# First attention rebuilt as 32 units of four heads of one batch, with keys and queries made by rows in the unit

## Chip, cores, metric

One core of one Trainium2 chip. The metric is the device time of one execution in microseconds, the median of the runs; lower is better.

## The reference

```python
# eight layers on x (8 batches x 128 tokens x 256), ctx (8 x 128 x 128); the diff touches the first:
x = x + tanh(g_xattn[0]) * attention0(layernorm(x), ctx)
def attention0(h, ctx):                       # 16 heads of 128
    q = rmsnorm((h @ Wq).reshape(B, 128, 16, 128), gq)      # root mean square over a head's 128
    k = rmsnorm((ctx @ Wk).reshape(B, 128, 16, 128), gk)
    v = (ctx @ Wv).reshape(B, 128, 16, 128)
    s = einsum("bqhd,bkhd->bhqk", q, k) / sqrt(128)
    return einsum("bhqk,bkhd->bqhd", softmax(s), v).reshape(B, 128, 2048) @ Wo
# then: an FFN with 4-bit weights (256 -> 2048 -> 256), attention with 16 heads of 16,
# a product in 8 bits, masked attention, an FFN of 704, attention with 32 heads of 8,
# a mixture of 16 experts of 176 with a shared one
x = x + tanh(g_ffn[0]) * ffn0(layernorm(x))   # and so on
```

## The kernel before

All eight batches stay in SBUF, and every layer runs as two stages of four batches. In the first attention a stage makes all keys by rows (16 wide products), takes their norm on VectorE and scales them, most on GpSimd, and then loops over the 16 heads. A step of the loop makes one head's queries for four batches already transposed, in three fp32r products per half of the inner size, transposes the keys, gets the sum of squares of the queries by a product with ones, and does scores, softmax and values of earlier heads with a lag of one to four steps. Wv and Wo are multiplied with each other beforehand; a head's result stays in H until the loop is over, and the outputs of the stage are then added up in a block of 64 products. VectorE also unpacks the 4-bit weights of the FFN between its steps.

Of the kernel before, what the change touches and what calls it, by code (L numbers as in the profile page):

```python
# [172 lines left out]
def build(nc, dram, out):  # L173
    with ExitStack() as ctx:
# [19 lines left out]
        ones = sb("ones", [P, P])  # L194
# [24 lines left out]
        q_var = sb("q_var", [P, 2, CB])  # L219
# [129 lines left out]
        def split_x(n):  # L349
# [13 lines left out]
            "const", "x", "x1", "ctx", "rows", "wq0", "wk0", "wvo0", "fp4_0", "fp4_1", "fp4_2", "L1", "L1rows",  # L363
# [4 lines left out]
        ones_set, g_chain, ctxT_mm, ctxT_cp, trig_arg, trig_sin = (  # L368
            sem("ones_set"), sem("g_chain"), sem("ctxT_mm"), sem("ctxT_cp"), sem("trig_arg"), sem("trig_sin"))
# [8 lines left out]
        k_mm, k_sq, k_cp, k_red, k_rstd, k_scaled_v, k_scaled_g, kT_mm, kT_cp = (  # L378
            sem("k_mm"), sem("k_sq"), sem("k_cp"), sem("k_red"), sem("k_rstd"), sem("k_scaled_v"),
            sem("k_scaled_g"), sem("kT_mm"), sem("kT_cp"))  # L380

        q_mm, q_cp, q_sq, ss_mm, s_mm, nb, ex, rs, p_norm, pt_mm, pt_cp, ot_mm, ot_cp = (
            sem("q_mm"), sem("q_cp"), sem("q_sq"), sem("ss_mm"), sem("s_mm"), sem("nb"), sem("ex"), sem("rs"),
# [3 lines left out]
        mask_set, gqk_set, ss_read, q_root = sem("mask_set"), sem("gqk_set"), sem("ss_read"), sem("q_root")  # L387
# [28 lines left out]
        def turn_bank(n, f):  # L416

            if n in (5, 6, 13, 14):
                return 7
            if n == 3:  # L420
                return 4
            if n in (4, 12):
                return 4 + f
            if n == 11:
                return (0, 2)[f]
            if n in (9, 10):
                return 0
            return f if n < 11 else 4 + f
# [14 lines left out]
        WIDE_INDEX = {0: 0, 1: 1, 8: 2, 9: 3}  # L443
# [5 lines left out]
        def _(sp):  # L449
# [76 lines left out]
        def _(pe):  # L526
# [9 lines left out]
            def keys0(a, b):  # L536

                for g in range(4):
                    u = 4 * b + g
                    if u >= 2:  # L540
                        pe.wait_ge(k_cp, 16 * a + u - 1)
                    nc.tensor.matmul(bank[2 + u % 2][:, :], ctxT[:, CB * a + b, :], L0_wk[:, 512 * g:512 * g + 512],  # L542
                                     start=True, stop=True).then_inc(k_mm, 1)

            def weight_products(which):

                units = [("n", i) for i in range(8)] if which == 0 else [("m", i) for i in range(8)] + [("n", i) for i in range(8)]
                base = 0 if which == 0 else 8
                for u, (kind, i) in enumerate(units):
                    if base + u >= 4:  # L550
                        pe.wait_ge(pre_cp, base + u - 3)
                    dst = bank[2 + (base + u) % 4]
                    for j in range(2):
                        h = 2 * i + j
                        if kind == "n":
                            wv = L0_wvT[:, h, :] if which == 0 else L2_wvT[:, h // 2, :]
                            wo = L0_wo[:, h, :] if which == 0 else L2_wo[:, h, :]
                            mm = nc.tensor.matmul(dst[:, j * 256:(j + 1) * 256], wv, wo, start=True, stop=True)
                        else:
                            for f in range(2):  # L560
                                mm = nc.tensor.matmul(dst[:, f * 256 + j * 128:f * 256 + (j + 1) * 128],
                                                      L2_wqT[:, h, f * P:(f + 1) * P], L2_wkT[:, h // 2, :],
                                                      start=True, stop=True)
                    mm.then_inc(pre_mm, 1)

            def wide(n):
                a, c, s = WIDE_INDEX[n], n % 2, n // 2
                base = HEADS * a
                if s == 0:
                    if a == 0:  # L570
                        pe.wait_ge(ld["wk0"], 16)
                        for b in range(CB):
                            keys0(0, b)
                        for f in range(2):
                            transpose_x(0, f)
                        pe.wait_ge(ld["wvo0"], 32)
                        pe.wait_ge(k_cp, 16)
                        weight_products(0)
                        pe.wait_ge(ones_set, 1)
                        pe.wait_ge(pre_cp, 8)  # L580
                    pe.wait_ge(k_cp, 16 * a + 16)
                else:
                    pe.wait_ge(pre_cp, 24)
                pe.wait_ge(xT_cp[c], 2 * s + 2)

                def outputs(batches, some_heads):
                    for b in batches:
                        for h in some_heads:

                            mm = nc.tensor.matmul(bank[6 + b // 2][:, (b % 2) * D:(b % 2 + 1) * D],  # L590
                                                  heads[:, h, b * P:(b + 1) * P], out_w[s][:, h, :],
                                                  start=(h == 0 and b % 2 == 0), stop=(h == HEADS - 1),
                                                  skip_group_check=True)
                    return mm

                for i in range(HEADS + 4):
                    if i < HEADS:
                        if i:
                            pe.wait_ge(q_sq if s == 0 else q_cp, base + i)
                        if s == 0:  # L600
                            pe.wait_ge(x0_low, n + 1)
                            pe.wait_ge(wq_low, i // 4 + 1)
                        else:
                            pe.wait_ge(x_low[c], part_of(n))
                            pe.wait_ge(m_low, i + 1)
                        for f in range(2):
# [12 lines left out]
                        if s == 0:  # L619
# [4 lines left out]
                            if i:  # L624
                                pe.wait_ge(kT_cp, base + i)
# [56 lines left out]
                for f in range(2):  # L682
                    transpose_x(n + 1, f)
# [2131 lines left out]
```

## Time and profile before

| what | value |
|---|---|
| median of 3 runs | 1146.59 us (1146.18 to 1155.82) |
| the profiled execution | 1150.55 us, span 1148.5 us |
| busy, share of the span | PE 90%, VectorE (DVE) 62%, ScalarE (ACT) 53%, GpSimd (POOL) 31% |
| mean granted TensorE clock | 0.971 of full speed |
| query products (L616), first to last start | 40.2 to 266.5 us |
| output products (L590), first to last start | 141.2 to 305.9 us |
| PE's idle time before L616 until ScalarE's square (L1316) | 31.5 us in 33 waits |
| ScalarE in the loop, ns of one | copies and squares of a bank 597 to 621, scaled copy 714, exponential 458 |
| VectorE, ns of one | reductions of 512 columns 669 and 688, four steps of unpacking 413, 1134, 499, 692 |
| GpSimd, ns of one | power of 4 columns 1007, scaling of 512 columns 1039 (probabilities), 1248 (keys) |

Busy time is the share in which an engine worked; it says nothing on whether others waited for it. Durations of neighbouring ScalarE and PE instructions overlap, so the step between two starts is what one costs in a row of them. A float32 matmul shows as two instructions (passes).

### The profile page before, as it was taken

Reading aid. Unit: us, or ns where it says so; the run is one execution under the profiler, and the core shown is the slowest. Engines: PE = TensorE matmul, PEld = TensorE weight load, DVE = VectorE, ACT = ScalarE, POOL = GpSimd, SP = SyncE. Lnnn points to the kernel's source line nnn. Section 1 sums busy time; section 2 is a strip of 40 time slices with the busy share of each in tenths; the row PEclk is TensorE's granted clock in tenths of the full one; section 3 lists DMA queues with packets and bytes.
Section 4 is the critical chain, followed back from the end, with each engine's and each line's share of the span. In section 5 each row is a group of like instructions: output and inputs, shape, how many; then the busy total and the mean of one; then the engine's idle time right before and its main releaser. Section 6 shows DMA issues by size and latency. Waiting matters only on the chain.

```text
span 1148.5 us, 18005 instructions
## 1 busy us (share of the span) xinstructions
PE 1039.3 (90%) x6140; PEld 814.6 (71%) x6148; DVE 707.4 (62%) x1508; ACT 613.4 (53%) x1996; POOL 353.1 (31%) x372
## 2 busy tenths in 40 slices
PE   6778898999999899878878999998879998799998
PEld 2677775889787788655567999995545655576775
DVE  4688833776267631256776555655767876865645
ACT  5756654785232211277855555553448998563442
POOL 0555411663265350056322321120122222750000
PEclk9999999999999999989999999999989999899899
DMA  8111100000100000220023000000020000000000
GB/s 310 37 37 48 45 20 0 1 19 25 52 1 1 1 1 1 79 106 1 2 82 144 1 1 2 1 1 27 1 108 1 2 2 2 0 1 1 19 1 19
DMA packets 14152, 34.49 MB, mean 30 GB/s; under 512 B 4080, under 2 KB 7792, under 8 KB 13040
## 3 DMA queue, kind: packets, MB, share of 16 engines
q1 hardware_dynamic: 14064, 33.35, 8.3%
q8 instruction: 51, 0.84, 0.3%
q14 instruction: 37, 0.30, 0.1%
HBM read 32.30 MB, written 1.05 MB: 29 GB/s over the span
## 4 chain that ended last, share of the span: by engine, by line
PE 69%; DVE 18%; ACT 6%; POOL 3%; issue 3%; DMA 1%; DVEq 0%; SPq 0%; ACTq 0%; POOLq 0%
PE bank L849 7%; PE bank L946 6%; PE bank L590 5%; PE bank L747 5%; PE bank L914 5%; PE bank L882 4%; PE bank L1094 4%; PE bank L715 3%; PE bank L1110 3%; PE bank L759 2%; PE bank L725 2%; PE bank L542 2%; PE bank L616 2%; DVE R L1912 2%; PE bank L1133 2%
## 5 line engine op out<-in xcount | busy, mean ns | idle before, releaser
L1566 ACT ACTIVATE S<-bank,n_max 128x128 f32<-128x128 f32 (+1 forms) x320 | 112.7, 437 | 6.3 <-DVE n_max L2527 6.3
L1566 ACT ACTIVATION_READ_ACCUMULATOR S<-bank,n_max 128x1 f32 x320 | 87.0, 281 | 0.0
L1333 ACT ACTIVATE S<-bank,neg_max,q_rstd 128x128 f32<-128x128 f32 x128 | 57.0, 458 | 50.6 <-DVE neg_max L1915 50.6
L2527 DVE TENSOR_REDUCE n_max<-bank 128x4 f32<-128x512 f32 (+1 forms) x96 | 60.0, 654 | 37.4 <-PE bank L1094 36.8
L1714 POOL TENSOR_TENSOR S<-S,row_sum 128x512 f32<-128x512 f32 x32 | 33.3, 1040 | 137.6 <-DVE row_sum L1908 137.6
L1421 ACT ACTIVATE S<-bank 128x512 f32<-128x512 f32 x32 | 19.1, 597 | 99.0 <-PE bank L849 99.0
L1908 DVE TENSOR_TENSOR S<-bank,S 128x512 f32<-128x512 f32 x32 | 22.1, 691 | 76.3 <-PE bank L849 75.0
L1742 POOL TENSOR_TENSOR H<-A,consts 128x448 f32<-128x448 f32 (+1 forms) x32 | 31.7, 994 | 111.8 <-PE bank L1094 75.5
L747 PE MATMUL bank<-A,H 128*128 128x256 f32 x256 | 61.1, 381 | 2.9 <-DVE H L2175 2.9
L882 PE MATMUL bank<-Bw,S 128*128 128x256 f32 x256 | 61.9, 387 | 0.0
L1110 PEld LDWEIGHTS bank<-consts,S 128*128 128x128 f32 (+1 forms) x328 | 36.5, 143 | 34.7 <-issue 21.4
L1378 ACT ACTIVATE S<-bank,neg_max 128x128 f32<-128x128 f32 x128 | 45.2, 365 | 29.6 <-DVE neg_max L1912 29.2
L590 PE MATMUL bank<-A,H 128*128 128x256 f32 x256 | 57.3, 380 | 1.3 <-DVE q_var L1911 1.3
L1094 PE MATMUL bank<-H,X 32*128 32x512 f32 (+1 forms) x192 | 55.2, 640 | 2.6 <-POOL H L1742 2.1
L1908 DVE TENSOR_TENSOR S<-bank,H 128x512 f32<-128x512 f32 (+1 forms) x48 | 33.1, 690 | 39.5 <-PE bank L928 32.0
L1677 POOL TENSOR_TENSOR q_rstd<-q_var,minus_half 128x4 f32<-128x4 f32 x32 | 32.2, 1007 | 80.9 <-DVE q_var L1911 80.9
L882 PEld LDWEIGHTS bank<-Bw,S 128*128 128x128 f32 x256 | 49.1, 194 | 8.4 <-issue 1.4
L590 PEld LDWEIGHTS bank<-A,H 128*128 128x128 f32 x256 | 48.0, 190 | 9.1 <-DVE q_var L1911 1.4
L1110 PE MATMUL bank<-consts,S 128*128 128x128 f32 (+1 forms) x328 | 47.4, 286 | 5.8 <-DVE x_sb L1915 2.7
L747 PEld LDWEIGHTS bank<-A,H 128*128 128x128 f32 x256 | 46.1, 190 | 8.9 <-DVE H L2175 4.0
L1515 ACT ACTIVATE S_r<-S 128x512 fp32r<-128x512 f32 (+1 forms) x48 | 30.3, 632 | 39.9 <-DVE S L1908 39.9
L946 PE MATMUL bank<-S_r,A_r 128*128 128x512 f32 x128 | 49.9, 440 | 0.2 <-DVE S_r L1908 0.2
(357 smaller groups left out, 3015.8 us busy)
## 6 DMA issues: line engine op xcount, KB each, us to landing
Bw<-in_L_wo SPq DMA_DIRECT2D x2, 2048.0 KB, 12.2
Bw<-in_moe_w SPq DMA_DIRECT2D x1, 3072.0 KB, 13.9
A<-in_moe_w SPq DMA_DIRECT2D x1, 2992.0 KB, 10.2
A<-in_L_wq SPq DMA_DIRECT2D x1, 2048.0 KB, 12.3
Bw<-in_L_wqT SPq DMA_DIRECT2D x1, 2048.0 KB, 7.7
x_sb<-in_x SPq DMA_DIRECT2D x2, 512.0 KB, 8.7
A<-in_L_wk SPq DMA_DIRECT2D x1, 1024.0 KB, 7.8
Bw<-in_L_wvT SPq DMA_DIRECT2D x1, 1024.0 KB, 6.1
```

The lines of the kernel that those rows point to most:

```text
L590: mm = nc.tensor.matmul(bank[6 + b // 2][:, (b % 2) * D:(b % 2 + 1) * D], heads[:, h, b * P:(b + 1) * P], out_w[s][:, h, :], start=(h == 0 ...
L747: mm = nc.tensor.matmul(bank[6 + b // 2][:, (b % 2) * D:(b % 2 + 1) * D], L2_heads[j % 4][:, b * P:(b + 1) * P], out_w[4][:, h, :], start= ...
L849: mm = nc.tensor.matmul(bank[2 * which + i % each][:, :], weights[:, f, :], x[:, f, :], start=(f == 0 and q == 0), stop=(f == 1 and q == 2))
L882: mm = nc.tensor.matmul(bank[6 + b // 2][:, (b % 2) * D:(b % 2 + 1) * D], gated[m % 4][0:w, b * P:(b + 1) * P], ff0_down[0:w, m, :], start ...
L914: mm = nc.tensor.matmul(bank[i % 2][0:w, :], weights[:, f, cols], x[:, f, :], start=(f == 0 and q == 0), stop=(f == 1 and q == 2))
L946: mm = nc.tensor.matmul(bank[6 + f][:, :], weights, h, start=(m == 0 and q == 0), stop=(m == size - 1 and q == 2))
L1094: mm = nc.tensor.matmul(dst[:, 0:w], nqT[bt % 2][rows, f * P:(f + 1) * P], kbd[f][rows, 0:w], start=True, stop=True)
L1110: mm = nc.tensor.transpose(bank[na.pt_bank[gi]][0:w, u * P:(u + 1) * P], np_ring[s][na.np_slot[gi]][:, u * w:(u + 1) * w], ident)
L1333: e = nc.scalar.activation(p_ring[h % 4][:, cols], bank[2 + h % 2][:, cols], ACT.Exp, bias=neg_max[:, h, b:b + 1], scale=q_rstd[:, h, b:b ...
L1566: e = nc.scalar.activation(p[:, cols], bank[na.s_bank[gi]][:, cols], ACT.Exp, bias=n_max[:, slot, 4 * j + u:4 * j + u + 1], accum_out=tota ...
L1908: return nc.vector.tensor_tensor(o, a, b, op)
L2527: nc.vector.tensor_reduce(top, sc, AX, ALU.max, negate=True).then_inc(n_nb, 1)
```

## The change

The two stages of the first attention become one run of 32 units. Unit u takes batch u // 4 and heads 4 (u % 4) to 4 (u % 4) + 3. It makes the keys of its four heads by rows (one product) and the queries by rows too (six products with the tokens as stationary side), squares both on ScalarE, adds the squares up on VectorE and takes the root on GpSimd. The keys are scaled on VectorE; keys and queries are transposed on TensorE and copied by ScalarE. The values of four heads are one product. Outputs are added up four steps behind the unit, in two banks. The products with ones are gone. The loads of the weights are cut in two and ordered anew, the product of Wv and Wo sits in steps 2 and 3, unpacking is spread over steps 5 to 28, and the split of the first FFN's gate weights no longer waits for the attention's last outputs. Keys, queries, scores, transposes and values have one bank each in the run (keys and queries share that of the transposes).

The diff, cut: the new functions of TensorE, ScalarE, GpSimd and VectorE in this order; most of the lines taken out are left out.

```diff
         q_ring, q2_ring, p_ring, pt_ring = ring(S, 0, 2), ring(S, 1024, 2), ring(S, 2048, 4), ring(S, 4096, 2)
-        heads = split(H[:, :], "p (h t) -> p h t", h=HEADS)
+        L0_squares, L0_qT, L0_queries = q2_ring, q_ring, ring(H, 1024, 2)
+        L0_keys, L0_kT, L0_heads = ring(H, 0, 2), ring(H, 2048, 2), ring(H, 3072, 2)
         xT = split(T[:, :], "p (c f t) -> p c f t", c=2, f=2)
-        L0_wq, L0_wq_lo, L0_wq_hi = (split(t[:, 0:4096], "p (f n) -> p f n", f=2) for t in (A, A_r, Bw_r))
+        L0_wq, L0_wq_lo, L0_wq_hi = (split(t, "p (f n) -> p f n", f=2)
+                                     for t in (A[:, 0:4096], A_r[:, 0:4096], H_r[:, 4096:8192]))
         L0_x_lo = split(T_r[:, :], "p (c f t) -> p c f t", c=2, f=2)
         L0_x_hi = split(X_r[:, 0:1024], "p (f t) -> p f t", f=2)
         L0_wk = A[:, 4096:6144]
...
+        L0_PRODUCTS = {2: range(0, 4), 3: range(4, 8)}
+        L0_X_AT = {6: (1, 0), 7: (1, 1), 24: (2, 0), 26: (2, 1)}
+        L0_X_SPLIT_AT = {0: 1, 1: 2, 2: 3, 10: 4, 14: 5, 18: 6, 22: 7}
+        UNPACK_AT = {i: i - 5 for i in range(5, 29)}
+        def slot(u):
+            return u % HEADS
...
-            load(L0_wk, dram["L0_wk"], "wk0")
-            load(A[:, 0:4096], dram["L0_wq"], "wq0")
-            load(gates[:, 0:4], dram["g_xattn"].partition_broadcast(P), "rows")
-            load(gates[:, 4:8], dram["g_ffn"].partition_broadcast(P), "rows")
-            load(gqk[:, 0:1], dram["gq"], "rows")
-            load(gqk[:, 1:2], dram["gk"], "rows")
+            load(L0_wk[:, 0:512], dram["L0_wk"][:, 0:512], "wk0")
+            wq = dram["L0_wq"].rearrange("p (f n) -> p f n", f=2)
+            load(L0_wq[:, :, 0:512], wq[:, :, 0:512], "wq0")
+            load(gates[:, 0:4], dram["g_xattn"].partition_broadcast(P), "gate")
+            load(gates[:, 4:8], dram["g_ffn"].partition_broadcast(P), "gate")
+            load(gqk[:, 0:1], dram["gq"], "gate")
+            load(gqk[:, 1:2], dram["gk"], "gate")
+            load(L0_wk[:, 512:2048], dram["L0_wk"][:, 512:2048], "wk1")
+            load(L0_wq[:, :, 512:2048], wq[:, :, 512:2048], "wq1")
+            load(Bw[:, 6144:8192], dram["L0_wvT"], "wvo0")
+            load(Bw[:, 8192:12288], dram["L0_wo"], "wvo0")
+            load(x_sb[:, CB:B, :], dram["x"][CB:B].rearrange("b p d -> p b d"), "x1")
-            load(Bw[:, 6144:8192], dram["L0_wvT"], "wvo0")
-            load(Bw[:, 8192:12288], dram["L0_wo"], "wvo0")
-            load(x_sb[:, CB:B, :], dram["x"][CB:B].rearrange("b p d -> p b d"), "x1")
...
-                            for b in range(CB):
-                                mm = nc.tensor.matmul(bank[6][:, b * P:(b + 1) * P],
-                                                      q2_ring[h % 2][:, b * P:(b + 1) * P], ones[:, :],
-                                                      start=True, stop=True)
-                            mm.then_inc(ss_mm, 1)
...
+            def layer0():
+                for i in range(BOTH + 5):
+                    if i < BOTH:
+                        b, g = divmod(i, 4)
+                        cols = slice(512 * g, 512 * g + 512)
+                        pe.wait_ge(ld["wk1" if i else "wk0"], 16)
+                        if i:
+                            pe.wait_ge(k_scaled, i)
+                        nc.tensor.matmul(bank[0][:, :], ctxT[:, b, :], L0_wk[:, cols], start=True, stop=True)\
+                            .then_inc(k_mm, 1)
+                        if i == 0:
                             for f in range(2):
+                                transpose_x(0, f)
+                            pe.wait_ge(xT_cp[0], 2)
+                    j = i - 1
+                    if 0 <= j < BOTH:
+                        pe.wait_ge(k_scaled, j + 1)
+                        if j:
+                            pe.wait_ge(qT_cp, j)
+                        if i - 1 in L0_X_AT:
+                            n, f = L0_X_AT[i - 1]
+                            pe.wait_ge(xT_cp[n % 2], 2 * (n // 2) + f + 1)
+                        for m in range(4):
+                            mm = nc.tensor.transpose(bank[2][:, m * P:(m + 1) * P],
+                                                     L0_keys[j % 2][:, m * P:(m + 1) * P], ident)
+                        mm.then_inc(kT_mm, 1)
+                    if i < BOTH:
+                        pe.wait_ge(x0_low, b + 1)
+                        pe.wait_ge(wq_low, min(i, 3) + 1)
+                        if i:
+                            pe.wait_ge(q_sq, i)
+                            pe.wait_ge(q_cp, i)
+                        tokens = slice(b * P, (b + 1) * P) if b < CB else slice((b - CB) * P, (b - CB + 1) * P)
                         for f in range(2):
+                            x_high_part, x_low_part = L0_x_hi[:, f, tokens], L0_x_lo[:, b // CB, f, tokens]
+                            high, low = L0_wq_hi[:, f, cols], L0_wq_lo[:, f, cols]
+                            for q, (x, weights) in enumerate(((x_high_part, high), (x_high_part, low),
+                                                              (x_low_part, high))):
+                                mm = nc.tensor.matmul(bank[1][:, :], x, weights,
+                                                      start=(f == 0 and q == 0), stop=(f == 1 and q == 2))
+                        mm.then_inc(q_mm, 1)
+                    j = i - 1
+                    if 0 <= j < BOTH:
+                        pe.wait_ge(q_cp, j + 1)
+                        pe.wait_ge(kT_cp, j + 1)
+                        for m in range(4):
+                            mm = nc.tensor.transpose(bank[2][:, m * P:(m + 1) * P],
+                                                     L0_queries[j % 2][:, m * P:(m + 1) * P], ident)
+                        mm.then_inc(qT_mm, 1)
+                    if i in L0_PRODUCTS:
+                        products0(L0_PRODUCTS[i])
+                    j = i - 2
+                    if 0 <= j < BOTH:
+                        pe.wait_ge(qT_cp, j + 1)
+                        if j:
+                            pe.wait_ge(ex, j)
+                        for m in range(4):
+                            cols = slice(m * P, (m + 1) * P)
+                            mm = nc.tensor.matmul(bank[3][:, cols], L0_qT[j % 2][:, cols], L0_kT[j % 2][:, cols],
+                                                  start=True, stop=True)
+                        mm.then_inc(s_mm, 1)
+                    j = i - 3
+                    if 0 <= j < BOTH:
+                        pe.wait_ge(p_norm, j + 1)
+                        if j:
+                            pe.wait_ge(pt_cp, j)
+                        for m in range(4):
+                            mm = nc.tensor.transpose(bank[4][:, m * P:(m + 1) * P],
+                                                     p_ring[j % 4][:, m * P:(m + 1) * P], ident)
+                        mm.then_inc(pt_mm, 1)
+                    j = i - 4
+                    if 0 <= j < BOTH:
+                        b, g = divmod(j, 4)
+                        pe.wait_ge(ot_cp, j + 1)
+                        if j == 0:
+                            pe.wait_ge(pre_cp, 8)
+                        if b in (4, 6) and g == 0:
+                            pe.wait_ge(resid_done[0], b // 2 - 1)
+                        for m in range(4):
+                            h = 4 * g + m
+                            mm = nc.tensor.matmul(bank[6 + b // 2 % 2][:, (b % 2) * D:(b % 2 + 1) * D],
+                                                  L0_heads[j % 2][:, m * P:(m + 1) * P], out_w[0][:, h, :],
                                                   start=(h == 0 and b % 2 == 0), stop=(h == HEADS - 1),
                                                   skip_group_check=True)
+                        if g == 3 and b % 2:
+                            mm.then_inc(y_ready[b // CB], 1)
+                    if i in L0_X_AT:
+                        pe.wait_ge(qT_cp, i)
+                        transpose_x(*L0_X_AT[i])
+                    j = i - 3
+                    if 0 <= j < BOTH:
+                        pe.wait_ge(pt_cp, j + 1)
+                        if j:
+                            pe.wait_ge(ot_cp, j)
+                        nc.tensor.matmul(bank[5][:, :], ctx_tok[:, j // 4, :], pt_ring[j % 2],
+                                         start=True, stop=True).then_inc(ot_mm, 1)
...
+            def layer0():
+                act.wait_ge(ld["gate"], 64)
+                nc.scalar.activation(tg[:, :], gates[:, :], ACT.Tanh).then_inc(tg_ready, 1)
+                for i in range(BOTH + 5):
+                    j = i - 4
+                    if 0 <= j < BOTH:
+                        act.wait_ge(ot_mm, j + 1)
+                        nc.scalar.activation(L0_heads[j % 2], bank[5][:, :], ACT.Copy).then_inc(ot_cp, 1)
+                    if i < BOTH:
+                        act.wait_ge(k_mm, i + 1)
+                        if i:
+                            act.wait_ge(k_red, i)
+                        nc.scalar.activation(L0_squares[0], bank[0][:, :], ACT.Square).then_inc(k_sq, 1)
+                    if i == 0:
+                        high_wq(0)
+                        for f in range(2):
+                            copy_xT(0, f)
+                        high_x0(0)
+                        act.wait_ge(gqk_set, 1)
+                    j = i - 1
+                    if 0 <= j < BOTH:
+                        act.wait_ge(kT_mm, j + 1)
+                        nc.scalar.activation(L0_kT[j % 2], bank[2][:, :], ACT.Copy, scale=gqk[:, 2:3]).then_inc(kT_cp, 1)
+                    if i < BOTH:
+                        act.wait_ge(q_mm, i + 1)
+                        if i:
+                            act.wait_ge(q_red, i)
+                        nc.scalar.activation(L0_squares[1], bank[1][:, :], ACT.Square).then_inc(q_sq, 1)
+                        nc.scalar.activation(L0_queries[i % 2], bank[1][:, :], ACT.Copy).then_inc(q_cp, 1)
+                    if i < 3:
+                        high_wq(i + 1)
+                    if i in L0_X_SPLIT_AT:
+                        high_x0(L0_X_SPLIT_AT[i])
+                    j = i - 1
+                    if 0 <= j < BOTH:
+                        act.wait_ge(qT_mm, j + 1)
+                        nc.scalar.activation(L0_qT[j % 2], bank[2][:, :], ACT.Copy).then_inc(qT_cp, 1)
+                    for u in L0_PRODUCTS.get(i, ()):
+                        copy_product(0, u)
+                    j = i - 3
+                    if 0 <= j < BOTH:
+                        act.wait_ge(pt_mm, j + 1)
+                        nc.scalar.activation(pt_ring[j % 2], bank[4][:, :], ACT.Copy).then_inc(pt_cp, 1)
+                    j = i - 2
+                    if 0 <= j < BOTH:
+                        act.wait_ge(nb, j + 1)
+                        for m in range(4):
+                            cols = slice(m * P, (m + 1) * P)
                             e = nc.scalar.activation(
+                                p_ring[j % 4][:, cols], bank[3][:, cols], ACT.Exp,
+                                bias=neg_max[:, slot(j), m:m + 1], scale=q_rstd[:, slot(j), m:m + 1],
+                                accum_out=row_sum[:, slot(j), m:m + 1])
                         e.then_inc(ex, 1)
+                    if i in L0_X_AT:
+                        copy_xT(*L0_X_AT[i])
+                    if i == BOTH:
+                        act.wait_ge(q_mm, BOTH)
+                        high_x(2)
...
                 if n == 2:
-                    high_x(2)
                     act.wait_ge(fp4_done, 24)
-                    stage_before(act, y_ready, 2)
                     high_weights(0)
                     high_weights(1)
+                    act.wait_ge(trig_arg, 1)
+                    nc.scalar.activation(trig[:, 4:6, :], trig[:, 2:4, :], ACT.Sin).then_inc(trig_sin, 1)
+                    stage_before(act, y_ready, 2)
...
+                def root(total, red, u):
+                    pool.wait_ge(red, u + 1)
+                    nc.gpsimd.tensor_scalar(total, total, 1.0 / P, 1e-5, ALU.mult, ALU.add).then_inc(g_chain, 1)
+                    chained[0] += 1
+                    pool.wait_ge(g_chain, chained[0])
+                    return nc.gpsimd.tensor_tensor(total, total, minus_half.broadcast_to([P, CB]), ALU.pow)
+                pool.wait_ge(g_chain, 1)
+                low_wq(0)
+                low_x0(0)
+                for i in range(BOTH + 3):
+                    j = i - 3
+                    if 0 <= j < BOTH:
+                        pool.wait_ge(rs, j + 1)
+                        v = p_ring[j % 4].rearrange("p (m k) -> p m k", m=4)
+                        nc.gpsimd.tensor_tensor(v, v, broadcast(row_sum[:, slot(j), :], [P, 4, P]), ALU.mult)\
+                            .then_inc(p_norm, 1)
+                    if i < BOTH:
+                        root(k_ss[:, slot(i), :], k_red, i).then_inc(k_root, 1)
+                        if i < 3:
+                            low_wq(i + 1)
+                        root(q_rstd[:, slot(i), :], q_red, i).then_inc(q_root, 1)
+                    if i in L0_X_SPLIT_AT:
+                        low_x0(L0_X_SPLIT_AT[i])
...
+            def unpack_bits(p, high):
+                packed, bits = fp4_slot[p % 3][0], fp4_tmp[0]
                 if not high:
                     dve.wait_ge(ld[f"fp4_{p % 3}"], 32 * (p // 3 + 1))
+                if p == 0:
+                    dve.wait_ge(pre_mm, 8)
                 link(ts(bits.bitcast(I32), packed.bitcast(I32), 24 if high else 28, 6,
                         ALU.logical_shift_left, ALU.arith_shift_right))
                 link(ts(bits.bitcast(U32), bits.bitcast(U32), 0x81C00000, None, ALU.bitwise_and))
+            def unpack_scale(p, high):
+                block_scale, (bits, biased) = fp4_slot[p % 3][1], fp4_tmp
                 link(ts(biased, bits, 2.0 ** -120, 2.0 ** 126, ALU.add, ALU.mult))
                 stt(ff0[p // 4][:, high, 512 * (p % 4):512 * (p % 4) + 512], biased, -64.0, block_scale,
                     ALU.add, ALU.mult).then_inc(fp4_done, 1)
                 dve.wait_ge(fp4_done, 2 * p + high + 1)
+            def layer0():
+                for i in range(BOTH + 4):
+                    piece = divmod(UNPACK_AT[i], 2) if i in UNPACK_AT else None
+                    if i < BOTH:
+                        dve.wait_ge(k_sq, i + 1)
+                        nc.vector.tensor_reduce(k_ss[:, slot(i), :], L0_squares[0].rearrange("p (m d) -> p m d", m=4), AX,
+                                                ALU.add).then_inc(k_red, 1)
+                    if i == 0:
+                        dve.wait_ge(ld["gate"], 64)
+                        ts(gqk[:, 2:3], gqk[:, 0:1], gqk[:, 1:2], float(P) ** -0.5, ALU.mult, ALU.mult)\
+                            .then_inc(gqk_set, 1)
+                    if piece:
+                        unpack_bits(*piece)
+                    if i < BOTH:
+                        dve.wait_ge(q_sq, i + 1)
+                        nc.vector.tensor_reduce(q_rstd[:, slot(i), :], L0_squares[1].rearrange("p (m d) -> p m d", m=4), AX,
+                                                ALU.add).then_inc(q_red, 1)
+                    j = i - 2
+                    if 0 <= j < BOTH:
+                        top = neg_max[:, slot(j), :]
+                        dve.wait_ge(s_mm, j + 1)
+                        link(nc.vector.tensor_reduce(top, bank[3][:, :].rearrange("p (m k) -> p m k", m=4), AX,
+                                                     ALU.max, negate=True))
+                        dve.wait_ge(q_root, j + 1)
+                        tt(top, top, q_rstd[:, slot(j), :], ALU.mult).then_inc(nb, 1)
+                    if i < BOTH:
+                        dve.wait_ge(k_root, i + 1)
+                        tt(L0_keys[i % 2].rearrange("p (m d) -> p m d", m=4),
+                           bank[0][:, :].rearrange("p (m d) -> p m d", m=4),
+                           k_ss[:, slot(i), :].unsqueeze(2).broadcast_to([P, 4, P]), ALU.mult).then_inc(k_scaled, 1)
+                    if piece:
+                        unpack_scale(*piece)
+                    j = i - 2
+                    if 0 <= j < BOTH:
+                        dve.wait_ge(ex, j + 1)
+                        nc.vector.reciprocal(row_sum[:, slot(j), :], row_sum[:, slot(j), :]).then_inc(rs, 1)
+                    if i == 1:
+                        dve.wait_ge(ld["x1"], 16)
+                        moments(1)
+                    if i == 3:
+                        normalise(1)
+                    if i == 9:
                         angles()
+                    if i == 12:
+                        residual(0, 0)
+                    if i == 20:
+                        residual(0, 1)
+                        dve.wait_ge(resid_done[0], 2)
+                        moments(2)
+                    if i == 22:
+                        normalise(2)
+                    if i == 28:
+                        residual(1, 0)
```

## Rows read from the trace of the kernel before

**Rows 1.** Busy time by stretch (us, x instructions): start, length, each engine, clock, DMA.
```profile
280.00:300.00 20.00, 20.00 (x107) 17.94 (x106) 5.05 (x8) 2.74 (x4) 0.00 (x0) 1.00 0.34 94
...
sum 320.00, PE 281.89 PEld 231.42 DVE 199.20 ACT 185.77 POOL 121.75; mean PE 17.62 PEld 14.46 DVE 12.45 ACT 11.61 POOL 7.61
```
**Rows 2.** Timeline of one loop step: start us, busy us, engine, line.
```profile
117.77 0.50 PE L616 MATMUL bank<-X_r,Bw_r 128*128 128x512 f32 x1 [0.39 <-ACT S L1316]
...
119.27 0.60 PE L627 MATMUL bank<-consts,H 128*128 128x128 f32 x4
...
119.71 1.06 PE L641 MATMUL bank<-ones,S 128*128 128x128 f32 x8
...
120.60 1.06 PE L652 MATMUL bank<-H,S 128*128 128x128 f32 x8
```
**Rows 3.** Groups of PE by line, 295 to 330 us.
```profile
L590 PE MATMUL bank<-A,H 128*128 128x256 f32 x53 | 11.6, 379 | 0.0
...
L849 PE MATMUL bank<-X_r,H_r 128*128 128x512 f32 x10 | 5.4, 541 | 2.5 <-POOL Bw_r L1860 2.5
```

More of the change, by code:

```diff
@@ L566, in wide, with product @@
[L566 to L571, printed above, removed]
-                        for b in range(CB):
-                            keys0(0, b)
-                        for f in range(2):
[L575 to L591, printed above, removed]
+            def product(which, kind, i, dst):
+                for j in range(2):
+                    h = 2 * i + j
+                    if kind == "n":
+                        wv = L0_wvT[:, h, :] if which == 0 else L2_wvT[:, h // 2, :]
+                        wo = L0_wo[:, h, :] if which == 0 else L2_wo[:, h, :]
+                        mm = nc.tensor.matmul(dst[:, j * 256:(j + 1) * 256], wv, wo, start=True, stop=True)
+                    else:
+                        for f in range(2):
+                            mm = nc.tensor.matmul(dst[:, f * 256 + j * 128:f * 256 + (j + 1) * 128],
+                                                  L2_wqT[:, h, f * P:(f + 1) * P], L2_wkT[:, h // 2, :],
+                                                  start=True, stop=True)
+                mm.then_inc(pre_mm, 1)
@@ new lines, in products0, with weight_products @@
+            def products0(units):
+                pe.wait_ge(ld["wvo0"], 32)
+                for u in units:
+                    if u >= 2:
+                        pe.wait_ge(pre_cp, u - 1)
+                    product(0, "n", u, bank[6 + u % 2])
+            def weight_products():
+                pe.wait_ge(pre_cp, 8)
+                for u, (kind, i) in enumerate([("m", i) for i in range(8)] + [("n", i) for i in range(8)]):
+                    if u >= 4:
+                        pe.wait_ge(pre_cp, 8 + u - 3)
+                    product(4, kind, i, bank[2 + u % 4])
@@ L682, in wide @@
-                for f in range(2):
-                    transpose_x(n + 1, f)
-                pe.wait_ge(ot_cp, base + HEADS)
-                for b in range(CB):
-                    mm = outputs([b], range(12 if b < 2 else 0, HEADS))
-                    if b % 2:
-                        mm.then_inc(y_ready[c], 1)
-                    if n == 0:
-                        keys0(1, b)
+                        if g == 3 and b % 2:
[3 more added lines that the diff above has]
+                        transpose_x(*L0_X_AT[i])
@@ L1221, in _ @@
                     narrow(n, (ffn if n == 4 else ffn2)(n - 1))
-                elif n == 8:
-                    layer2()
                 else:
-                    {WIDE: wide, FFN: moe, FP8: fp8}[kind](n)
+                    {0: layer0, 8: layer2}[n]() if kind == WIDE else {FFN: moe, FP8: fp8}[kind](n)
         @block.scalar
@@ new lines, in high_x0 @@
+            def high_x0(b):
+                act.wait_ge(xT_cp[b // CB], 2)
+                if b >= CB:
+                    act.wait_ge(q_mm, 4 * (b - CB) + 4)
+                tokens = slice(b % CB * P, (b % CB + 1) * P)
+                nc.scalar.activation(L0_x_hi[:, :, tokens], xT[:, b // CB, :, tokens], ACT.Copy).then_inc(x0_high, 1)
+            def layer0():
[13 more added lines that the diff above has]
+                        high_wq(0)
+                        for f in range(2):
+                            copy_xT(0, f)
[30 more added lines that the diff above has]
+                            cols = slice(m * P, (m + 1) * P)
@@ L1623, in _ @@
                     layer2()
-                elif n in (0, 1):
-                    wide(n)
+                elif n == 0:
+                    layer0()
                 elif n >= 14:
@@ L1638, in _ @@
             chained[0] += 1
-            def wide(n):
-                a, s = WIDE_INDEX[n], n // 2
-                base = HEADS * a
+            def layer0():
                 def low_wq(g):
@@ L1874, in _ @@
                     nc.gpsimd.memset(H[:, 1024:2048], 0.0).then_inc(vpad_zero, 1)
-                if n in (0, 1):
-                    wide(n)
+                if n == 0:
+                    layer0()
                 elif n == 8:
@@ L2637, in angles @@
             def angles():
-                dve.wait_ge(ld["rows"], 160)
+                dve.wait_ge(ld["rows"], 96)
                 link(ts(qn_col[:, :], qn_col[:, :], NAR[2].scale, None, ALU.mult))
@@ L2685, in _ @@
                     continue
-                if n == 9:
+                if n == 1:
+                    layer0()
+                elif n == 9:
                     layer2()
-                elif kind == WIDE:
-                    wide(n)
                 elif n >= 14:
```

407 lines of the change are left out of this document (47 added, 360 removed).

## The prediction

> The first attention ends at about 306 us, where the last output product (L590) runs, and TensorE is the engine that sets its length: it is busy for 282 of the first 320 us. From 280 to 300 us it is full with little but outputs, while VectorE and ScalarE idle [rows 1]. In the loop it loses 31.5 us to ScalarE's copy and square of the one query bank (table).
>
> TensorE's own work per unit afterwards, by the steps between starts in the loop: queries 1.4 us, scores 0.89, three sets of transposes at 0.44 [rows 2]. An output pass takes 0.22 us, eight of them 1.8; a 512-wide pass is twice that, so keys and values cost 0.87 each for two [rows 3]. Together 7.2 us, 229 us for 32 units. Before, the same sum is about 242 us, keys and outputs included: the products with ones (0.89 us a unit, 29 us) leave, the query transposes (14 us) come. The rest of the gain has to come from overlap.
>
> The other engines fit under 7.2 us, but not by much. ScalarE: seven bank copies or squares at 0.48 to 0.6 us and four exponentials at 0.45, 5.3 to 6.1 us. VectorE: about 3.1 us of reductions and scaling and 2.7 us of unpacking in 24 units, 5.8 to 6.5. GpSimd: two powers at 1.0 and one scaling at 1.04, about 3.5 (table). All banks are single, so I take 7.8 us a unit.
>
> Sum: first keys at about 12 us, four slow first units 42, 28 units at 7.8 make 218, emptying 18: the stage ends at 290 instead of 306. The wait of 2.5 us at the FFN's start, for split weights that can now be made earlier, goes too [rows 3]. 1146.6 - 16 - 2.5 = 1128.
>
> The strongest way to the other side: the queue order of VectorE and ScalarE on single banks puts unpacking, the maximum and the exponentials of a unit in a row, and the unit takes 8.8 us; 28 us more, 1156 us.
>
> I predict 1128 us, range 1110 to 1150. Faster by over 1%: 0.68; within 1%: 0.2; slower by over 1%: 0.12.

## The result, and the profile after

| | before | after |
|---|---|---|
| median | 1150.89 us (4 runs, 1146.18 to 1155.82) | 1113.47 us (4 runs, 1112.97 to 1118.31) |
| ratio after / before | | 0.9684, 95% interval 0.9623 to 0.9744 |
| span of the profiled execution | 1148.5 us | 1111.2 us |
| busy PE / DVE / ACT / POOL | 90 / 62 / 53 / 31% | 91 / 61 / 57 / 34% |
| first FFN's first product | 308.8 us | 276.6 us |

The time fell by 37.4 us. The first FFN's first product comes 32.2 us earlier; the other 5 us of the span lie behind it, in code that is nearly the same.

The changed kernel by stretch, in the columns of [rows 1]: the start, the steady run of units, the emptying, and the first FFN.

```profile
10.00:61.00 51.00, 35.56 (x155) 25.77 (x154) 25.14 (x64) 29.82 (x66) 25.97 (x30) 1.00 0.42 150
61.00:258.00 197.00, 194.31 (x1052) 151.38 (x1051) 135.26 (x298) 158.65 (x419) 104.54 (x141) 1.00 0.12 35
258.00:276.60 18.60, 15.53 (x70) 11.26 (x69) 3.33 (x8) 10.74 (x29) 4.53 (x5) 0.91 0.00 1
276.60:440.60 164.00, 160.21 (x713) 131.65 (x714) 83.22 (x172) 39.69 (x80) 67.72 (x50) 0.99 0.01 2
```

The same view of the kernel before, cut at its own loops: first loop, outputs and the second half's keys, second loop, outputs.

```profile
40.00:145.00 105.00, 86.83 (x595) 76.83 (x596) 85.92 (x175) 64.62 (x195) 54.24 (x47) 0.98 0.12 36
145.00:195.00 50.00, 45.58 (x189) 31.66 (x187) 17.70 (x36) 22.56 (x43) 3.73 (x3) 1.00 0.04 11
195.00:281.00 86.00, 83.94 (x609) 77.68 (x610) 62.38 (x143) 63.31 (x190) 48.05 (x46) 0.98 0.03 7
281.00:308.80 27.80, 25.29 (x130) 22.26 (x130) 6.52 (x11) 5.14 (x11) 1.55 (x3) 1.00 0.27 77
```

In its first loop TensorE was idle for 18 of 105 us, and VectorE busy for 86 (82%). In the steady run of the changed kernel TensorE is idle for 2.7 of 197 us. Its chain (start, length, what) shows one unit as TensorE's groups end to end, 7.03 us from keys to keys, as [rows 2] show a step of before with a wait ahead of the queries:

```profile
62.00 0.86 PE bank L589 x2
62.86 0.44 PE bank L604 x4
63.29 1.39 PE bank L619 x6
64.68 0.44 PE bank L627 x4
65.11 0.89 PE bank L639 x8
66.01 0.44 PE bank L648 x4
66.44 1.73 PE bank L661 x8
68.17 0.86 PE bank L675 x2
69.03 0.86 PE bank L589 x2
```

Keys, key transposes, queries, query transposes, scores, probability transposes, outputs, values. Most steps take 7.03 to 7.05 us, those with transposes of x and one in which VectorE makes angles for a later layer 7.4 to 7.5, and one takes 9.1, where VectorE does a residual and the moments of the next layer norm.

Units counted by their own starts give the parts of the stage: the first unit's keys, the fifth unit's keys, and the key transposes with which the emptying begins.

```profile
8.89 2.05 PE L589 MATMUL bank<-A,ctxT 128*128 128x512 f32 x2 [1.27 <-DMA A<-in_L_wk]
...
54.80 1.02 PE L589 MATMUL bank<-A,ctxT 128*128 128x512 f32 x2
...
256.21 0.60 PE L604 MATMUL bank<-consts,H 128*128 128x128 f32 x4
```

So four units take 45.9 us, the next 28 take 201.4 (7.19 each), and the emptying takes 20.2, until the last output ends at 276.4 us.

### The profile page after: what moved, and what is told of

The parts are those of the page before. It is cut to its first block, busy times and chain, and to the rows that moved or that the text cites. A ratio compares the mean times of both kernels' runs of the same rounds, so it can differ in the third digit from the quotient of the medians.

```text
span 1111.2 us, 17494 instructions
## 1 busy us (share of the span) xinstructions
PE 1012.1 (91%) x5820; PEld 778.8 (70%) x5828; DVE 682.2 (61%) x1479; ACT 634.3 (57%) x2033; POOL 373.9 (34%) x446
## 4 chain that ended last, share of the span: by engine, by line
PE 76%; DVE 12%; ACT 6%; issue 2%; POOL 2%; DMA 1%; DVEq 0%; SPq 0%; ACTq 0%; POOLq 0%
PE bank L835 8%; PE bank L932 6%; PE bank L733 5%; PE bank L900 5%; PE bank L868 4%; PE bank L661 4%; PE bank L619 4%; PE bank L1080 4%; PE bank L701 3%; PE bank L1096 3%; PE bank L589 3%; PE bank L639 2%; PE bank L745 2%; PE bank L675 2%; PE bank L711 2%
## 5 line engine op out<-in xcount | busy, mean ns | idle before, releaser
L1670 POOL TENSOR_TENSOR S<-S,row_sum 128x512 f32<-128x512 f32 x32 | 33.3, 1040 | 136.3 <-DVE row_sum L1864 136.3
L733 PE MATMUL bank<-A,H 128*128 128x256 f32 x256 | 61.1, 381 | 2.9 <-DVE H L2096 2.9
L661 PE MATMUL bank<-A,H 128*128 128x256 f32 x256 | 62.3, 387 | 0.7 <-ACT H L1267 0.7
L1864 DVE TENSOR_TENSOR S<-bank,H 128x512 f32<-128x512 f32 (+1 forms) x48 | 33.1, 690 | 39.6 <-PE bank L914 32.2
L1645 POOL TENSOR_TENSOR S<-S,row_sum 128x512 f32<-128x512 f32 x32 | 34.3, 1073 | 60.3 <-DVE row_sum L2048 60.3
L1480 ACT ACTIVATE H<-bank 128x512 f32<-128x512 f32 (+1 forms) x48 | 28.6, 596 | 38.5 <-PE bank L900 38.5
## 6 DMA issues: line engine op xcount, KB each, us to landing
Bw<-in_L_wo SPq DMA_DIRECT2D x2, 2048.0 KB, 15.4
```

The lines of the kernel that those rows point to most:

```text
L661: mm = nc.tensor.matmul(bank[6 + b // 2 % 2][:, (b % 2) * D:(b % 2 + 1) * D], L0_heads[j % 2][:, m * P:(m + 1) * P], out_w[0][:, h, :], st ...
L1864: return nc.vector.tensor_tensor(o, a, b, op)
```

## What held the loop before

Two readings are to be told apart. The prediction's: TensorE waits for ScalarE's square of the one query bank. The other: VectorE's queue sets the step, and ScalarE is itself late. One step of the first loop of the kernel before, VectorE, GpSimd and ScalarE:

```profile
113.78 1.04 POOL L1694 TENSOR_TENSOR S<-S,row_sum 128x512 f32<-128x512 f32 x1
113.91 0.92 DVE L1915 SCALAR_TENSOR_TENSOR neg_max<-neg_max,q_rstd 128x4 f32<-128x4 f32 x1 [0.53 <-POOL q_rstd L1677]
114.76 0.41 DVE L1911 TENSOR_SCALAR R<-R 128x512 int32<-128x512 int32 x1
114.78 1.29 POOL L1662 TENSOR_TENSOR H<-H,k_ss 128x512 f32<-128x512 f32 x1
114.87 0.46 ACT L1333 ACTIVATE S<-bank,neg_max,q_rstd 128x128 f32<-128x128 f32 x1 [1.70 <-DVE neg_max L1915]
115.21 1.15 DVE L1912 TENSOR_SCALAR R<-R 128x512 uint32<-128x512 uint32 x1
116.39 0.43 DVE L1911 TENSOR_SCALAR R<-R 128x512 f32<-128x512 f32 x1
116.62 0.60 ACT L1310 ACTIVATE S<-bank 128x512 f32<-128x512 f32 x1
116.85 0.69 DVE L1915 SCALAR_TENSOR_TENSOR Bw<-R 128x512 f32<-128x512 f32 x1
117.10 0.61 ACT L1316 ACTIVATE S<-bank 128x512 f32<-128x512 f32 x1
117.58 0.69 DVE L2132 COPY H<-bank 128x512 f32<-128x512 f32 x1
117.77 0.50 PE L616 MATMUL bank<-X_r,Bw_r 128*128 128x512 f32 x1 [0.39 <-ACT S L1316]
```

TensorE's release is ScalarE's square at 117.10, as the prediction said. But ScalarE came to it only behind its exponentials, and these had waited 1.70 us for VectorE's bound of the maximum. VectorE goes from one instruction to the next with 0.53 us idle in a step of 5.61, a wait for GpSimd's power. Two of its instructions are long beside GpSimd: the bound, four columns wide, takes 0.92 us and ends with GpSimd's scaling of the probabilities (114.82), and the mask of the unpacking (`bitwise_and`) takes 1.15 us beside the scaling of the keys, where the steps of unpacking on either side of it take 0.4. Later in the same kernel, when no key scaling is left to do, the same mask has no GpSimd instruction beside it and takes 0.43 us, and VectorE's own step is 4.89 us instead of 5.61:

```profile
128.89 0.43 DVE L1912 TENSOR_SCALAR R<-R 128x512 uint32<-128x512 uint32 x1
```

## The experiments

### On the kernel before: unpacking cut short

```diff
-                link(ts(bits.bitcast(I32), packed.bitcast(I32), 24 if high else 28, 6,
-                        ALU.logical_shift_left, ALU.arith_shift_right))
-                link(ts(bits.bitcast(U32), bits.bitcast(U32), 0x81C00000, None, ALU.bitwise_and))
-                link(ts(biased, bits, 2.0 ** -120, 2.0 ** 126, ALU.add, ALU.mult))
-                stt(ff0[p // 4][:, high, 512 * (p % 4):512 * (p % 4) + 512], biased, -64.0, block_scale,
+                stt(ff0[p // 4][:, high, 512 * (p % 4):512 * (p % 4) + 512], block_scale, -64.0, block_scale,
```

> The kernel before, with the unpacking of the 4-bit weights cut to its last instruction (the FFN's weights are then not the right ones; 2.1 us of VectorE per piece left out). Theory 1, the first loop's step of 5.61 us is VectorE's queue, and TensorE's own step is 4.9: some 15 steps lose 0.7 us each, 8 to 12 us less than the kernel before. Rival, the prediction's reading, that the one query bank and ScalarE's copy of it hold TensorE: nothing changes, within 2 us.

Measured: 1130.28 us, ratio 0.9815 (0.9753 to 0.9876), 20.7 us less than the 1151.03 us of before measured beside it. The plain steps of the first loop went from 5.61 to 4.93 us, and the FFN's first product from 308.8 to 290.7 us. TensorE in the same 105 us as above, in which the loop now ends sooner, idle 7.6 instead of 18.2 us:

```profile
40.00:145.00 105.00, 97.41 (x680) 87.37 (x681) 57.16 (x135) 73.20 (x207) 60.69 (x49) 1.00 0.13 41
```

More than I expected: I had counted the plain steps alone, and the long ones of that loop lost more (7.06, 7.05 and 8.07 us became 4.94, 5.19 and 4.93). Between its first and its last queries the first loop got 15.4 us shorter; some 4 of them are plain steps.

### On the kernel before: a second bank for the queries

```diff
-                        if i:
-                            pe.wait_ge(q_sq if s == 0 else q_cp, base + i)
+                        if i >= 2:
+                            pe.wait_ge(q_sq, base + i - 1)
+                        if n and i == 1:
+                            pe.wait_ge(resid_done[0], 2)
...
-                                mm = nc.tensor.matmul(bank[0][:, :], weights, x,
+                                mm = nc.tensor.matmul(bank[7 * (i % 2)][:, :], weights, x,
-                            mm = nc.tensor.matmul(bank[5 + 2 * (h % 2)][:, b * P:(b + 1) * P],
+                            mm = nc.tensor.matmul(bank[5][:, b * P:(b + 1) * P],
```

ScalarE and VectorE read the banks that TensorE now writes; those lines are left out here.

> The kernel before, with the queries of even and odd heads in two banks in turn, and the values in one bank instead of two. Rival (the prediction's reading: 31.5 us of waits for ScalarE's square of the one query bank are what the loop loses): 12 us or more less than the kernel before. Theory 1, VectorE's queue sets the first loop's step: TensorE only waits elsewhere, change within 3 us either way.

Measured: 1150.08 us, ratio 1.0 (0.997 to 1.0031). The wait for ScalarE's square is gone from TensorE's list; others stand in its place, first of all one for VectorE's copy of the values (engine, line, waited for, us, times, longest):

```profile
PE bank L680 <- DVE H L2134: 13.0, 9, 2.9
PE bank L629 <- ACT H L1320: 3.9, 3, 2.3
```

VectorE's plain steps were 5.61, 5.99 and 5.35 us in turn, 5.65 in the mean, against 5.61 before: TensorE's waits moved and VectorE's pace stayed. Since the values had only one bank here, this run alone shows only that a bank for the queries taken from the values gives nothing; a ninth bank wasn't there to try. That VectorE sets the pace rests on the run before this one and on the next, which leave all banks as they were.

### On the kernel before: GpSimd's key scaling cut to a sixteenth

```diff
+                    v = v[:, :, 0:8]
-                    nc.gpsimd.tensor_tensor(v, v, broadcast(k_ss[:, h, :], [P, CB, P]), ALU.mult)\
+                    nc.gpsimd.tensor_tensor(v, v, broadcast(k_ss[:, h, :], [P, CB, 8]), ALU.mult)\
```

> The kernel before, with GpSimd's scaling of the keys of heads 2 to 15 cut from 128 columns per batch to 8 (the other columns stay unscaled, so scores are other ones). Theory 1 with its cause in the trace (VectorE's step with the mask of the unpacking takes 1.13 us beside GpSimd's key scaling and VectorE's bound of the maximum 0.9 us beside GpSimd's probability scaling): the mask falls to about 0.43 us, the step of the first loop from 5.61 to about 4.9 us, 7 to 10 us less than the kernel before. Rival, the mask is slow by itself: 1.13 us stays and the time is within 2 us.

Measured: 1137.93 us (10 runs, 1132.73 to 1148.08), ratio 0.9887 (0.9844 to 0.9929), 13.1 us less. In the profiled execution the FFN's first product came at 297.0 us, 11.8 earlier. VectorE does the same work as before; the mask now takes 0.43 us and most plain steps 4.93 to 4.98:

```profile
106.76 1.04 POOL L1695 TENSOR_TENSOR S<-S,row_sum 128x512 f32<-128x512 f32 x1
106.90 0.92 DVE L1916 SCALAR_TENSOR_TENSOR neg_max<-neg_max,q_rstd 128x4 f32<-128x4 f32 x1 [0.53 <-POOL q_rstd L1678]
107.76 0.49 POOL L1663 TENSOR_TENSOR H<-H,k_ss 128x32 f32<-128x32 f32 x1
108.19 0.43 DVE L1913 TENSOR_SCALAR R<-R 128x512 uint32<-128x512 uint32 x1
```

The bound still takes 0.92 us, since the scaling of the probabilities beside it stayed.

### On the changed kernel: scores twice

```diff
-                        for m in range(4):
+                        for m in list(range(4)) * 2:
                             mm = nc.tensor.matmul(bank[3][:, cols], L0_qT[j % 2][:, cols], L0_kT[j % 2][:, cols],
```

> The changed kernel with every unit's four score products made twice (the same sums again, into the same bank). Theory 1, the units run at TensorE's own length: 28 to 32 units longer by the 0.89 us between the starts of scores and probability transposes, 25 to 28 us more, about 1140 us, and the step from unit to unit goes from 7.04 to 7.93 us. Rival, another engine or a wait sets the step and TensorE has room: under 10 us more, the step stays near 7.1 us.

Measured: 1137.78 us, 24.3 us more than the 1113.47 of the change (ratio to before 0.9888, 0.9821 to 0.9956). Two starts of keys in a row:

```profile
158.66 1.02 PE L589 MATMUL bank<-A,ctxT 128*128 128x512 f32 x2
...
166.58 1.02 PE L589 MATMUL bank<-A,ctxT 128*128 128x512 f32 x2
```

7.92 us: the step grew by the whole 0.89 us. Of the 28.5 us of added work, 24.3 showed. In the profiled executions the fifth unit's keys start at 54.8 us in the change and at 54.7 here, so the first units took their share in their waits; the step with the residual and moments, 8.94 us from keys to keys, is as long in both. In the emptying the clock fell to half in the change and not here.

### On the changed kernel: VectorE and ScalarE with more to do

```diff
+                        link(nc.vector.tensor_reduce(k_ss[:, slot(i), :], L0_squares[0].rearrange("p (m d) -> p m d", m=4),
+                                                     AX, ALU.add))
                         nc.vector.tensor_reduce(k_ss[:, slot(i), :], L0_squares[0].rearrange("p (m d) -> p m d", m=4), AX,
                                                 ALU.add).then_inc(k_red, 1)
...
+                        nc.scalar.activation(R[:, 4096:4608], bank[4][:, :], ACT.Copy)
                         nc.scalar.activation(pt_ring[j % 2], bank[4][:, :], ACT.Copy).then_inc(pt_cp, 1)
```

> The changed kernel with one VectorE reduction of 512 columns more per unit (the sum of the key squares, made twice, 0.69 us) and one ScalarE copy of a bank more per unit (the transposed probabilities, also to a place that nobody reads, 0.5 us), 32 of each, 22 and 16 us of work. Theory 1, only TensorE sets the units and the other two have room (VectorE 13 to 16, ScalarE 16 of 20 us busy): the step stays 7.04 us, the first and last units cost 0.5 to 1 us each more, in all 0 to 5 us more. Rival, the prediction's 7.8 us, that the other engines nearly set the step: 15 us or more.

Measured: 1121.62 us, 8.1 us more, outside both expectations and nearer to the first. The median lies between two pairs: 1116.48 and 1117.59 us with a mean granted clock of 0.978 and 0.975, which is 3 to 4 us above the change, and 1125.65 and 1126.01 with 0.961 and 0.966. The plain step stayed 7.04 us, between these two:

```profile
150.12 0.48 PE L619 MATMUL bank<-H_r,X_r 128*128 128x512 f32 x1
...
157.16 0.48 PE L619 MATMUL bank<-H_r,X_r 128*128 128x512 f32 x1
```

Most of the loss sits in two steps that carry other work of VectorE's: that with the residual and moments went from 9.1 to 12.7 us, and the one with the angles from 7.4 to 8.6. The profiled execution is the slowest of the four, and the long step holds more than a wait. TensorE's wait for the scaled keys grew by 1.2 us, first the change's, then this run's:

```profile
184.71 1.10 PE L589 MATMUL bank<-A,ctxT 128*128 128x512 f32 x2 [1.73 <-DVE H L1864]
...
187.24 2.04 PE L589 MATMUL bank<-A,ctxT 128*128 128x512 f32 x2 [2.94 <-DVE H L1865]
```

Towards the end of that wait the clock fell to half, until about 193 us, which it did not do there in the change; some 3 us of this execution's loss are passes at half clock. So 38 us of added work cost 3 to 4 us in the two faster executions and 8 in the median, and VectorE's room runs out where its work for other stages falls.

### On the changed kernel: the FFN's weight split back behind the outputs

```diff
                     act.wait_ge(fp4_done, 24)
+                    stage_before(act, y_ready, 2)
                     high_weights(0)
...
                 if n == 2:
+                    stage_before(pool, y_ready, 2)
                     for i in range(len(TILES[1])):
```

The places where the two waits stood in the changed kernel, behind the split, are taken out.

> The changed kernel with the split of the first FFN's gate weights on ScalarE and GpSimd put back behind the attention's last outputs, as in the kernel before; all else as changed. If the FFN's earlier start is the 2.5 us of the trace before (TensorE's wait for the low parts), the kernel takes 2 to 4 us more and that wait comes back at the FFN's first product, longer if the clock falls to half in it again. If the split had been hidden anyway: within 1 us.

Measured: 1114.59 us (1113.31 to 1115.67), 1.1 us more. The wait came back in full (2.52 us), but the FFN's first product moved only from 276.6 to 277.9 us, and 0.6 us of that was there already at the last unit's keys, ahead of the split. The first rows are the change's (start, length, busy PE, PEld, DVE, ACT, POOL, clock):

```profile
268.00:270.00 2.00, 1.19 (x6) 1.07 (x7) 0.00 (x0) 0.50 (x1) 0.75 (x1) 0.85 0.00 0
270.00:272.00 2.00, 2.00 (x6) 1.58 (x5) 0.00 (x0) 0.10 (x1) 0.00 (x0) 0.50 0.00 0
272.00:274.00 2.00, 1.74 (x4) 0.73 (x3) 0.00 (x0) 0.23 (x1) 0.00 (x0) 0.80 0.00 0
```

And these are the run's with the split put back:

```profile
270.00:272.00 2.00, 2.00 (x10) 1.63 (x9) 0.00 (x0) 0.60 (x1) 0.00 (x0) 1.00 0.00 0
...
276.00:278.00 2.00, 0.14 (x1) 0.17 (x2) 1.93 (x5) 1.98 (x4) 1.70 (x3) 1.00 0.46 135
278.00:280.00 2.00, 2.00 (x7) 1.63 (x8) 0.00 (x0) 1.97 (x5) 2.00 (x4) 0.73 0.00 0
280.00:282.00 2.00, 2.00 (x6) 1.52 (x6) 0.00 (x0) 1.47 (x4) 2.00 (x4) 0.50 0.00 0
```

In the profiled execution of the change the clock fell to half in the emptying, over the last outputs; in this run's it fell in the FFN's first products. Either has one such fall between 258 and 290 us. In the change it costs time ahead of the first product, in this run behind it, which is why the first product moved less than the wait. How much of the small median difference is the wait and how much the fall can't be parted at this size.

## Why the prediction was right, and where it was off

The forecast was 1128 us, 18.5 us less than the 1146.6 then known for the kernel before, in a range of 1110 to 1150. Measured were 1113.5 us, 37 us less than the 1150.9 measured beside it. The direction was right, the size too small. The sum had 13 us from fewer passes, which came about as counted; how much of the old loop's loss would go it could not say, having the wrong cause for it. That the result lay inside the range is owed to the width of the range as much as to the sum.

The main cause: after the change the attention runs at TensorE's own length, with less of it, while before its first loop ran at VectorE's. Both halves are shown by runs. With the four score products of each unit made twice, the changed kernel took 1137.8 us, 24.3 us more, and its step grew from 7.04 to 7.92 us: work on TensorE counts there at nearly its full price. On the kernel before, with three of the four VectorE instructions of unpacking left out, the time fell by 20.7 us, to 1130.3, and the plain step of the first loop from 5.61 to 4.93 us. The rest is less work: the removed product with ones (0.89 us per unit, 28.5 us) against the added query transposes (0.44, 14 us) is about 14 us less on TensorE by the counts of passes. The FFN's first product came 18.1 us earlier with the short unpacking, and 32.2 earlier with the change. The 14.1 us between these two are TensorE's work and not its waits: from 8.8 us to that product it is busy for 262.2 us with the short unpacking and for 246.5 in the change, and idle for 19.7 and 21.3. The change does lose 9 us more of idle time than the kernel before up to 40 us (13.0 against 4.1), where it waits for the normalised x (5.0 us) and for scaled keys (5.6 us until 61).

Point by point:

- TensorE's work per unit was put at 7.2 us from the spacing of its passes in the old loop. It measured 7.04 us. This step held.
- The step was then raised to 7.8 us, since every bank is single and VectorE and ScalarE looked nearly full. This is the mis-sized term: 28 units at 7.8 make 218 us, and they took 201.4. Most steps came out at 7.03 to 7.05 us; the few that carry transposes of x, angles or a residual added 4.3 us in all. With one VectorE reduction and one ScalarE copy more in each unit, 38 us of work in all, the plain step was still 7.04 us and the kernel took 1121.6 us, 8.1 more (3 to 4 more in the faster two of its four executions). A bank held once does not cost time when all that frees it fits into TensorE's other work of the same step: keys, queries, scores and outputs each use another bank, and copy and square of one run while TensorE is at the next.
- The first four units were put at 42 us from 12 us on, so until 54 us. They began at 8.9 us and lasted until 54.8; that the end fits is two errors of 3 to 4 us against each other. Their query passes started 0.43 us apart in the first two units and 0.23 apart later. The emptying was put at 18 us and took 20.2. So 54 + 218 + 18 = 290 became 54.8 + 201.4 + 20.2 = 276.4 us.
- The loss of the old loop was put down to ScalarE's copy and square of the one query bank, from 31.5 us of waits in the profile. This number counts the same waits twice, at the matmuls (14.0 us in 16 places) and at the weight loads that run beside them (17.4 in 17); TensorE's matmuls waited 14.0 us. And the reading was wrong: ScalarE and its bank untouched, the plain step fell from 5.61 to 4.93 us once VectorE's queue was shorter. With a second query bank (and one bank less for the values) the kernel before took 1150.1 us, ratio 1.0 (0.997 to 1.0031), and TensorE waited 13.0 us for VectorE's copy of the values instead. ScalarE was only the last link: its exponentials had waited 1.70 us per step for VectorE's bound of the maximum, and its copy of the queries stood behind them. What TensorE waits for names the last link, and the engine with hardly any idle time in the step (VectorE, 0.53 us of 5.61, waiting for GpSimd's power) names the limit.
- VectorE was also taken at its durations of before, 2.7 us per unit for unpacking. It was slow there for a reason that the change removed. The mask of the unpacking took 1.15 us beside GpSimd's scaling of the keys; after the change, which scales the keys on VectorE from the bank, it takes 0.43. With GpSimd's key scaling cut to a sixteenth, and VectorE's work untouched, the kernel before took 1137.9 us, 13.1 less, and its step fell from 5.61 to 4.93 us. The Trainium skill, SBUF — State Buffer, section Who interferes with whom, says that VectorE and GpSimd share a pair of ports under an exclusive lock, so that the later one blocks, and that a tensor_scalar can take it. The trace agrees: the mask began at 115.21 us, GpSimd's scaling ended at 116.07, and the mask at 116.36, and the same mask with nothing of GpSimd's beside it took 0.43. The same section of the Trainium skill says that a VectorE instruction with two inputs in SBUF contends with a GpSimd instruction that reads SBUF. That would explain the bound of the maximum, which has two such inputs and ended within 0.02 us of GpSimd's scaling of the probabilities. But in the changed kernel the bound, now a plain product of two, takes 0.16 us although GpSimd's power of four columns (1.01 us) runs beside it, so here the rule is not borne out for so small an instruction of GpSimd's.
- The wait of 2.5 us at the FFN's start was predicted to go, and it went. With the split of the FFN's weights put back behind the outputs the changed kernel took 1114.6 us, only 1.1 more and within the spread of its executions, although the wait of 2.5 us was back. In the profiled executions the clock fell to half once in either around this point: over the last outputs in the change, after idle stretches of up to 2.1 us, and in the first FFN products in the other, after that of 2.5. So the runs show about 1 us for this term, not 2.5.
- Behind the FFN's first product the changed kernel is 5.1 us shorter (834.6 against 839.7 us). No cause in the change is shown for that. A kernel whose edit lies wholly ahead of this point, that with the second query bank, took 834.9 us there, and the one with GpSimd's key scaling cut took 846.7; the executions differ in how often the clock is granted in full.
- The way to the other side, a step of 8.8 us because the queues of VectorE and ScalarE put a unit's work in a row, did not come. It showed in one step: where VectorE also does a residual and the moments, the step takes 9.1 us, and 12.7 with the added VectorE and ScalarE work, of which some 2 to 3 us are passes at half clock.

## What to carry to other kernels

When a wait is put down to one engine, follow it two links back before giving it a bank: the limit is the engine that has hardly any idle time in the step, here VectorE, and relief of the last link, paid for with a bank of another product, gave nothing. Check that the sum of waits doesn't count matmuls and weight loads both. Size a new pipeline's step from the longest engine's passes where each other engine's instructions of a step fit under it (here the step held with ScalarE at about 6.1 of 7.04 us), and look for loss in the steps that carry extra work of another stage. Durations of VectorE that were read beside GpSimd work on the same memory are not its own; moving that work off GpSimd can free both.

## What the runs showed of the hardware

- A four-column VectorE instruction took 0.92 us beside a GpSimd instruction of 1.04, and 0.16 us in the changed kernel beside a GpSimd power of four columns; a 512-column mask 1.15 us beside GpSimd's 1.29, 0.43 when GpSimd's was cut to 0.49, and 0.43 with none beside it. I had read both as the instructions' own cost.
- At the end of the attention TensorE had idle stretches of up to 2.1 us, and the granted clock then fell to 0.5 once, which is 1.2 instead of 2.4 GHz. With the FFN's split put back it stayed at 1.00 there, and fell behind the next idle stretch, of 2.5 us. With more work on VectorE and ScalarE it fell in a wait of 2.9 us in the middle of the attention, where a wait of 1.7 us in the change left it at 1.00.
